# Routed experts on eight cores: shares by way of DRAM, four output banks, another division of the inner blocks

### What is the reference?

```python
x = x + gnn(layernorm(x), x2, adj, ...)          # 4096 x 128, adj 4096 x 4096
x = x + ffn(layernorm(x), ...)                    # top half of the rows by a router
x = x + weights(adj) @ (layernorm(x) @ W + B)
x = x + moe(layernorm(x), ...)

def moe(x, Wg, bg, W1, b1, W2, b2):               # E = 8 experts, top 2, D = 128, H = 512
    gate_scores = x @ Wg.T + bg
    topk_scores, topk_idx = top_k(gate_scores, 2)
    combine = sum(softmax(topk_scores)[..., None] * one_hot(topk_idx, 8), axis=-2)
    out = 0
    for e in range(8):
        h = relu(x @ W1[e].T + b1[e])
        out = out + combine[..., e:e + 1] * (h @ W2[e].T + b2[e])
    return out
```

### What was edited?

The shares no longer go through TensorE: the transposed shares of the eight experts are stored to DRAM (8 x 512) and read back in four transfers, two experts each, spread to all partitions, into buffers of their own. The output banks are 5, 0, 7, 6, 5, 0, 7, 5 by expert, and down(e) waits for combine(e - 3) where it waited for combine(e - 2). Of each expert's inner blocks ScalarE now makes hfull of blocks 2 and 3, and VectorE of 0 and 1. VectorE has a new order of its work from expert 3 on, with the combinations further behind. The tiles of ones and their preparation on GpSimd and ScalarE are gone.

```diff
-    KP = HB - 1
+    KP, HF = HB - 1, HB - 2
...
+        SG = 2
+        shares = [hspare[:, q * SG * CW:(q + 1) * SG * CW] for q in range(E // SG - 1)] + [ms[:, :, :].rearrange("p b c -> p (b c)")]
+        cbs = [shares[e // SG][:, e % SG * CW:(e % SG + 1) * CW] for e in range(E)]
...
+        def low_order(e):
+            return (2, 0, 1) if e == 2 else (0, 1, 2)[:2 if e == E - 1 else KP]
+        def y_bank(e):
+            return bank[(5, 0, 7, 6, 5, 0, 7, 5)[e]]
...
+            sp.wait_ge(cT_ready, 1)
+            sp.dma_start(share_dram[:, :], cTs[0:E, :]).then_inc(share_stored, 16)
+            sp.wait_ge(share_stored, 16)
+            for q in range(E // SG):
+                sp.dma_start(shares[q], share_dram[q * SG:(q + 1) * SG, :].rearrange("e c -> (e c)").partition_broadcast(P)).then_inc(share_in[q], 16)
...
-            place_ones()
...
-            for half, buf in enumerate((outt, x3)):
-                act.wait_ge(ones_placed, half + 1)
-                act.activation(pick[:, half * E // 2:(half + 1) * E // 2, :], buf[:, :, :], ACT.Copy).then_inc(pick_ready, 1)
...
-            def hidden_high(e, blocks=range(KP)):
+            def hidden_high(e, blocks=range(HF)):
...
+            def hidden_late(e, k):
+                h = own_half(e)
+                a, n = cols["moe_b1"][0] + HB * e + k, (HB - HF) * e + k - HF + 1
+                act.wait_ge(up2_done, HB * e + k + 1)
+                if e >= 2:
+                    if k < KP:
+                        act.wait_ge(hlo_ready, KP * (e - 1))
+                    else:
+                        act.wait_ge(hlo_last, e - 1)
                     act.wait_ge(down2_done, e - 1)
+                act.activation(hfull[e % 2][:, k, h], bank[1 + k][:, h], ACT.Relu, bias=wp[:, a:a + 1]).then_inc(hfull_late, 1)
+                act.wait_ge(hfull_late, n)
+                act.activation(hhi[e % 2][:, k, h], hfull[e % 2][:, k, h], ACT.Copy).then_inc(hhi_ready if k < KP else hhi_last, 1)
...
-            for e in range(E):
-                if e:
-                    share(e)
-                if 0 < e < E - 2:
-                    hidden_high(e + 2)
-                if 0 < e < E - 2:
-                    hidden_last(e + 2)
+            hidden_late(2, 2)
+            hidden_late(2, 3)
             act.wait_ge(cT_done, 1)
+            act.activation(cTs[0:E, :], bank[7][0:E, :], ACT.Copy).then_inc(cT_ready, 1)
+            hidden_high(2)
+            for e in range(3, E):
+                hidden_high(e)
+                hidden_late(e, 2)
+                hidden_late(e, 3)
...
-            def hidden_full(e, blocks=range(KP)):
+            def hidden_full(e, blocks=range(HF)):
...
             hidden_full(2)
+            last_low(2)
+            hidden_full(3)
+            last_low(3)
+            hidden_full(4)
             combine(0)
-            hidden_full(3, range(0, 1))
-            last_low(2)
-            hidden_full(3, range(1, KP))
+            last_low(4)
             combine(1)
-            for e in range(2, E):
-                if e + 2 < E:
-                    hidden_full(e + 2)
-                if e + 1 < E:
-                    last_low(e + 1)
-                combine(e)
+            hidden_full(5)
+            combine(2)
+            last_low(5)
+            combine(3)
+            hidden_full(6)
+            combine(4)
+            last_low(6)
+            hidden_full(7)
+            combine(5)
+            last_low(7, 2)
+            last_low(7)
+            combine(6)
+            combine(7)
...
-                pe.matmul(share_bank(e)[:, :], pick[:, e, :], cTs[:, :], start=True, stop=True).then_inc(cb_done, 1)
...
             def expert_down(e):
                 pe.wait_ge(w2_in[e // EG], 32)
-                pe.wait_ge(y_used, e - 1)
...
+                if e == 2:
+                    pe.wait_ge(cT_ready, 1)
+                if e >= 3:
+                    pe.wait_ge(y_used, e - 2)
+                for i, k in enumerate(low_order(e)):
+                    pe.wait_ge(hlo_ready, KP * e + i + 1)
+                    expert_block(e, k, i == 0, False)
...
+            expert_up(3)
+            for e in range(2, E):
+                if 2 < e < E - 1:
+                    expert_up(e + 1)
+                expert_down(e)
```

More of the change, by code:

```diff
@@ L21, in link, with build_program @@
         self.wait()
-def build_program(nc, adj_tiles, x_in, x2_in, wpack_in, rows_in, moe_w1_in, moe_w2_in, sens_dram, parts_dram, out, cols, first_cols, rows):
+def build_program(nc, adj_tiles, x_in, x2_in, wpack_in, rows_in, moe_w1_in, moe_w2_in, sens_dram, parts_dram, share_dram, out, cols, first_cols, rows):
     f32, f32r, bf16 = mybir.dt.float32, mybir.dt.float32r, mybir.dt.bfloat16
@@ L110, in build_program @@
         mparts = under("mparts", [P, 4, CW])
-        pick = under("pick", [P, E, P])
         hT = sb("hT", [P, HB, CW])
@@ L164, in build_program @@
         comb = sb("comb", [P, CT, E])
-        combr = sb("combr", [P, CT, E], f32r)
-        comb2 = sb("comb2", [P, CT, 2 * E])
         first = ExitStack()
@@ L214, in build_program @@
         zlo = sb("zlo", [P, CW], f32r)
-        cTs = sb("cTs", [P, CW], f32r)
+        cTs = sb("cTs", [P, CW])
         w2hi = sb("w2hi", [P, E, HB, D], f32r)
@@ L218, in build_program @@
         cmp = ms[:, 1, 0:15 * T].rearrange("p (s t) -> p s t", s=15)
-        cbs = [ms[:, s, :] for s in range(2)]
+        SG = 2
+        shares = [hspare[:, q * SG * CW:(q + 1) * SG * CW] for q in range(E // SG - 1)] + [ms[:, :, :].rearrange("p b c -> p (b c)")]
+        cbs = [shares[e // SG][:, e % SG * CW:(e % SG + 1) * CW] for e in range(E)]
         gsum = hT[:, HB - 1, :]
@@ L237, in own_half @@
             return HALF[1] if e < 2 else slice(0, CW)
-        def share_bank(e):
-            return bank[7 if e < E - 1 else 1]
+        def low_order(e):
+            return (2, 0, 1) if e == 2 else (0, 1, 2)[:2 if e == E - 1 else KP]
+        def y_bank(e):
+            return bank[(5, 0, 7, 6, 5, 0, 7, 5)[e]]
         def W(name):
@@ L295, in build_program @@
         up_a_done, hfull_a, hhi_a, hlo_a = sem("up_a_done"), sem("hfull_a"), sem("hhi_a"), sem("hlo_a")
-        ones_placed = sem("ones_placed")
-        pick_ready, whi_ready, wlo_ready = sem("pick_ready"), sem("whi_ready"), sem("wlo_ready")
+        whi_ready, wlo_ready = sem("whi_ready"), sem("wlo_ready")
         zhi_ready, zlo_ready, zT2_ready = sem("zhi_ready"), sem("zlo_ready"), sem("zT2_ready")
         gate_done, diff_ready, exp_ready, comb_ready = sem("gate_done"), sem("diff_ready"), sem("exp_ready"), sem("comb_ready")
-        cT_cleared, cT_done, cT_ready, cb_done, cb_ready = sem("cT_cleared"), sem("cT_done"), sem("cT_ready"), sem("cb_done"), sem("cb_ready")
+        cT_done, cT_ready, share_stored = sem("cT_done"), sem("cT_ready"), sem("share_stored")
+        share_in = [sem(f"share_in{q}") for q in range(E // SG)]
         up2_done, hhi_ready, hfull_ready, hlo_ready = sem("up2_done"), sem("hhi_ready"), sem("hfull_ready"), sem("hlo_ready")
-        hfull_last, hhi_last, hlo_last = sem("hfull_last"), sem("hhi_last"), sem("hlo_last")
+        hfull_late, hhi_last, hlo_last = sem("hfull_late"), sem("hhi_last"), sem("hlo_last")
         down2_done, y_used, acc_done = sem("down2_done"), sem("y_used"), sem("acc_done")
@@ L545, in _ @@
             late_scale(NC - 1, NC)
-            def place_ones():
-                pool.memset(cTs[:, :].bitcast(f32), 0.0).then_inc(cT_cleared, 1)
-                pool.wait_ge(xa_used, T)
-                for half, buf in enumerate((outt, x3)):
[L552 to L556, removed]
-            place_ones()
             def first_low(e, k):
@@ L575, in _ @@
                     pool.wait_ge(down2_done, e - 1)
-                for k in range(KP):
-                    pool.wait_ge(hhi_ready, e * KP + k + 1)
+                for i, k in enumerate(low_order(e)):
+                    pool.wait_ge(hhi_ready, e * KP + i + 1)
                     h = own_half(e)
@@ L794, in hidden_high @@
                 for k in blocks:
-                    act.wait_ge(hfull_ready, e * KP + k + 1)
+                    act.wait_ge(hfull_ready, e * HF + k + 1)
                     act.activation(hhi[e % 2][:, k, h], hfull[e % 2][:, k, h], ACT.Copy).then_inc(hhi_ready, 1)
-            def hidden_last(e):
+            def hidden_late(e, k):
                 h = own_half(e)
-                a = cols["moe_b1"][0] + HB * e + KP
-                act.wait_ge(up2_done, HB * (e + 1))
+                a, n = cols["moe_b1"][0] + HB * e + k, (HB - HF) * e + k - HF + 1
+                act.wait_ge(up2_done, HB * e + k + 1)
                 if e >= 2:
-                    act.wait_ge(hlo_last, e - 1)
+                    if k < KP:
+                        act.wait_ge(hlo_ready, KP * (e - 1))
+                    else:
+                        act.wait_ge(hlo_last, e - 1)
                     act.wait_ge(down2_done, e - 1)
[L806 to L815, removed]
```

(95 more changed lines are left out.)

### What did one profiled run look like?

How to read it: one execution, slowest core, us unless ns; L and a number is a source line. 1 busy time by engine, 2 the same in 40 slices (tenths; PEclk the granted TensorE clock), 3 DMA queues, 4 the chain that set the end, 5 groups by cost and what they waited for, 6 DMA issues and landing times.

```text
span 557.3 us, 7163 instructions; the slowest of 8 cores (553.0 to 557.3 us)
## 1 busy us (share of the span) xinstructions
PE 547.5 (98%) x2478; PEld 435.5 (78%) x2478; DVE 407.9 (73%) x776; ACT 346.1 (62%) x510; POOL 186.8 (34%) x175
## 2 busy tenths in 40 slices
PE   8899999999999999999999999999999999999997
PEld 4588878888887888888888888888866665889876
DVE  5565649967778888868786696766559878646897
ACT  3667558866766757756764864455326765728763
POOL 2476659211006032011222110421202341425784
PEclk9999999999999999999999999999999999999999
DMA  8888986898673988996998778795049800950000
GB/s 209 287 298 266 238 309 234 311 311 278 208 277 118 305 281 244 294 326 175 305 297 274 248 275 282 238 270 187 1 144 321 290 1 1 244 210 1 2 1 20
DMA packets 37317, 119.55 MB, mean 215 GB/s; under 512 B 4000, under 2 KB 4768, under 8 KB 37152
## 3 DMA queue, kind: packets, MB, share of 16 engines
q1 hardware_dynamic: 37280, 119.08, 67.3%
HBM read 102.03 MB, written 17.04 MB: 214 GB/s over the span
## 4 chain that ended last, share of the span: by engine, by line
PE 77%; DVE 7%; ACT 5%; DMA 4%; POOL 3%; issue 2%; SPq 1%; ACTq 0%; DVEq 0%; POOLq 0%
PE bank L1334 22%; PE bank L1336 21%; PE bank L1335 21%; PE bank L1417 4%; PE bank L1384 3%; PE bank L1518 3%; DMA raw<-adj_tiles_dram 2%; DMA VM<-x_dram 2%; ACT hT L597 2%; DVE alo L886 1%; ACT ahi L606 1%; PE bank L1374 1%; POOL rs_y L436 1%; DVE XU L1185 1%; DVE hlo L1261 1%
## 5 line engine op out<-in xcount | busy, mean ns | idle before, releaser
L886 DVE TENSOR_TENSOR alo<-raw,ahi 128x1024 fp32r<-128x1024 f32 x127 | 167.0, 1323 | 97.3 <-ACT ahi L606 96.8
L1334 PE MATMUL bank<-ahi,xhi 128*128 128x512 f32 x512 | 202.2, 395 | 3.9 <-DVE alo L886 3.5
L606 ACT ACTIVATE ahi<-raw 128x1024 fp32r<-128x1024 f32 x127 | 133.4, 1056 | 114.5 <-PE bank L1336 105.9
L1335 PE MATMUL bank<-alo,xhi 128*128 128x512 f32 x512 | 199.5, 390 | 0.0
L1336 PE MATMUL bank<-ahi,xlo 128*128 128x512 f32 x512 | 199.4, 389 | 0.0
L1334 PEld LDWEIGHTS bank<-ahi,xhi 128*128 128x128 f32 x512 | 96.1, 188 | 27.1 <-DVE alo L886 5.6
L1336 PEld LDWEIGHTS bank<-ahi,xlo 128*128 128x128 f32 x512 | 96.1, 188 | 20.5
L1335 PEld LDWEIGHTS bank<-alo,xhi 128*128 128x128 f32 x512 | 96.2, 188 | 20.3 <-issue 0.7
L492 POOL TENSOR_SCALAR rs_v<-mv 128x4 f32<-128x4 f32 x7 | 4.2, 607 | 151.4 <-DVE mv L936 151.4
L516 POOL TENSOR_TENSOR phi<-stage,cp 128x512 fp32r<-128x512 f32 x16 | 21.8, 1365 | 86.6 <-DMA stage<-moe_w_dram 86.6
L579 POOL TENSOR_TENSOR hlo<-hfull,hhi 128x512 fp32r<-128x512 f32 (+1 forms) x24 | 31.1, 1325 | 9.6 <-ACT hhi L796 9.6
(11 more groups left out here) (247 smaller groups left out, 814.8 us busy)
## 6 DMA issues: line engine op xcount, KB each, us to landing
raw<-adj_tiles_dram SPq DMA_DIRECT2D x127, 512.0 KB, 6.6
sens<-adj_tiles_dram SPq DMA_DIRECT2D x16, 512.0 KB, 7.3
sens_dram<-sens SPq DMA_DIRECT2D x16, 512.0 KB, 8.9
wt<-sens_dram SPq DMA_DIRECT2D x8, 1024.0 KB, 11.3
stage<-moe_w_dram SPq DMA_DIRECT2D x16, 256.0 KB, 6.5
parts_dram<-phi SPq DMA_DIRECT2D x16, 256.0 KB, 6.8
parts_dram<-plo SPq DMA_DIRECT2D x16, 256.0 KB, 7.7
w1hi<-parts_dram SPq DMA_DIRECT2D x4, 512.0 KB, 20.6
```

The costliest lines, as they stand in the source:

```text
L606: act.activation(ahi[n % R1][:, :], raw[n % A1][:, :], ACT.Copy).then_inc(hi_ready, 1)
L886: dve.tensor_tensor(alo[n % R1][:, :], raw[n % A1][:, :], ahi[n % R1][:, :].bitcast(f32), ALU.subtract).then_inc(lo_ready, 1)
L1334: pe.matmul(dst, whi, mhi, start=start, stop=False)
L1335: pe.matmul(dst, whi, mlo, start=False, stop=False)
```

### How fast was the old version?

| | before |
|---|---|
| time, median of 3 runs | 558.83 us (558.24 to 559.66) |
| profiled execution, its own time | 559.04 us |
| its span, slowest core | 557.3 us (cores 553.0 to 557.3) |
| TensorE busy | 547.5 us, 98% of the span |
| VectorE busy | 407.9 us, 73% |
| ScalarE busy | 346.1 us, 62% |
| GpSimd busy | 186.8 us, 34% |
| granted TensorE clock, 450 to 557 us | 1.0 |

### What happened to the run time?

Change in run time: +0.44%.

| | before | after |
|---|---|---|
| time | 559.25 us (558.24 to 559.85) | 560.65 and 561.93 us |
| ratio after / before, 95% interval | | 1.0044 [1.0027, 1.0060] |
| profiled execution, its own time / slowest span | 559.04 / 557.3 us | 561.93 / 560.2 us |
| TensorE, VectorE, ScalarE, GpSimd busy, slowest core | 547.5, 407.9, 346.1, 186.8 us | 547.6, 405.5, 345.3, 180.0 us |
| expert stage, by core | 51.2 to 51.3 us on all eight | 53.0 us on four, 54.0 to 55.6 us on four |

The kernel became slower by 0.44%, about 2.5 us (0.0044 x 559). Two more executions after the change, at 603 and 604 us with some cores at a clock near 0.9, are disturbed and are left out.

What follows compares the result with a forecast made beforehand. It took VectorE's in-order round trip to ScalarE, not TensorE, to bound the expert stage: cycles of 6.1 + 7.8 + 7.8 + 6.1 us end the path 3.8 us later, tail unchanged. It predicted 562.5 us, 8 in 10 between 559.2 and 565.0.

Steps and rivals of the forecast that it cites:

- The share products and ScalarE's copies go: Expert stage: eight share products of 0.23 us each leave TensorE's chain; gain about 2 us if TensorE stayed full.
- TensorE doesn't stay full: Expert stage: VectorE's round trip to ScalarE makes cycles of 6.1 us, 7.8 with the combination, against TensorE's 5.5 us.
- The sum: VectorE's path from hidden_full(2) to combine(6) ends at 556.1, where the last accumulation ended at 552.3: 3.8 us more.
- the first cycle: Starts with hidden_full(3) near 520.7: hidden_full(2) 0.3 us earlier than 518.03, taking 1.4 us, then last_low(2) 1.5 us.
- The four cycles: From hidden_full(3) to hidden_full(7) on VectorE: 6.1 + 7.8 + 7.8 + 6.1 us, reaching 548.5.
- the last full combination: After hidden_full(7) at 548.5: ScalarE's work ends at 553.1, last_low(7) at 554.6, combine(6) at 556.1.
- The shares should land before the first combination: DRAM store and four reads of shares, 2 MB in all, land before combine(0), near 528, and cost little.
- The other side: Late blocks: ScalarE's work overlaps better, TensorE stays full, share products simply gone: 557.0 us; faster by over 0.3% given 0.14.

### Why was the prediction right, and where a step of it missed?

The main cause of the 0.44% is the new order of VectorE's work. It puts the next expert's bias and Relu (hidden_full(e+1)) behind the low part of the last block (last_low(e)), and that waits for ScalarE's six instructions on expert e, which in turn wait for hidden_full(e). With that interleaving alone put back, the expert stage took 49.0 us where it took 53.0, and the kernel 558.15 us, 0.9983 of the time before. The new division of the blocks takes part: with it alone undone, the stage took 51.1 us and the kernel 558.87 us, 0.9999 of the time before. So the loss needs both, and of the two the order is worth more (4.0 us of stage against 1.9). On top of that, TensorE's clock fell after the gaps that the order opened: in the profiled execution that cost three of eight cores 1.0 to 2.4 us, and on a fourth 2.6 us were lost to it together with a late transfer.

- **The share products and ScalarE's copies go, worth about 2 us if TensorE stays full.** Right. With the earlier interleaving the stage was 49.0 us on the cores that waited for no share, against 51.2 before: 2.2 us.
- **TensorE doesn't stay full: cycles of 6.1, 7.8, 7.8 and 6.1 us on VectorE against 5.5 us on TensorE.** Right, by mechanism and nearly by size: 5.95, 7.24, 7.71 and 6.31 us on a core at full clock. With the division of the blocks undone, which shortens ScalarE's part, they were 6.5 to 6.8 us until expert 6, and the stage 51.1 us; the mechanism follows its terms.
- **The sum: VectorE's path to its last accumulation ends 3.8 us later than before.** This is the step that was mis-sized: at full clock the stage grew by 1.7 us (52.98 against 51.26). The forecast had the first cycle, hidden_full(3), start 0.9 us too late: hidden_full(2) came 0.6 us earlier instead of 0.3, and last_low(2) took 0.69 us instead of 1.46, the mean of the low parts of the last block before. The four cycles were 0.6 us shorter in sum. From hidden_full(7) to the last full combination it took 5.6 us and not 6.1. The mean of 1.46 us was one over instructions with GpSimd at work beside them; where GpSimd stood still the same instruction took 0.68 or 0.69.
- **What the prediction left out: the clock.** It reasoned at one price per product, 0.23 us, and never asked what gaps on TensorE do to that price. After two gaps ahead of the last expert's down products (2.1 and 1.1 us from the start of one product to the start of the next, where a full stream has 0.23), products came every 0.43 us on four of eight cores, and the stage took 54.0 to 55.6 us. With added products in the gaps and nothing else altered it was 53.0 us on all eight. The Trainium skill, "TensorE: Matmul & The Clock Gate", Part 1, says that a gate grants the array 1.2 or 2.4 GHz by how busy it has lately been. The trace agrees: products came 0.43 us apart at a granted clock of 0.50 and 0.23 us apart at 1.00.
- **The shares should land before the first combination and cost little.** Half right. On three of eight cores VectorE waited 0.3 to 1.1 us for them. Reading other data without the store took those waits away and left the ratio to before at 1.0040, so they aren't where the time went. On the core with the longest wait, though, a gap on TensorE was 2.3 us and not 1.1, and there the clock fell once more; how much of that core's loss is wait and how much is clock stays open.
- **The predicted 562.5 us against 560.65 and 561.93.** The total was near for a partly wrong reason: a path over-estimated by about 2 us, and a clock loss of about the same size on some cores, which wasn't foreseen; that the two nearly cancel is luck. With the clock kept up by added products the kernel took 560.58 us, 1.9 us under the forecast.
- **The other side: ScalarE overlaps better, 557.0 us.** TensorE stayed full only with the earlier order, and then the time was 558.15 us, with five of eight cores waiting 0.6 to 1.6 us for the shares.

What stays open: why some cores kept their clock and others lost it through gaps of like length. Cores 1, 4, 5 and 7 show the same gaps at 53.0 us. The earlier division together with the earlier interleaving wasn't tried, nor was that interleaving with a shorter way for the shares.

### What carries over to other kernels?

When an engine works in program order, write down, for each of its instructions, which other engine must have answered and what that engine waited for in turn; if the next item's first step stands behind the answer to the last item's, the round trip is the cycle, whatever the engines' busy shares say. Put the next item's first step ahead of that wait, and freed time on the bottleneck becomes a gain: here the same change went from 1.0044 to 0.9983 of the time by the order alone. Price a new gap on TensorE at more than its length where the clock may fall: here that cost 1.0 to 2.4 us more on three cores and nothing on four. And take prices of VectorE from instructions that had the same neighbours.

### What did the runs show of the hardware?

VectorE's hlo of 128x512 (two inputs in SBUF) has no one price. Over four of these kernels and four cores each it took 0.68 or 0.69 us wherever GpSimd didn't work beside it or did so for less than 0.4 us, and each one that took more, 0.76 to 1.78 us, had GpSimd at work for 0.6 us or longer. The reverse doesn't hold: with the earlier division one of them took 0.69 us though GpSimd worked all along. With VectorE's earlier interleaving the hlo of experts 4 to 6 runs mostly ahead of GpSimd's blocks and takes 0.68 us where it took 1.3 to 1.75. The Trainium skill, "GPSIMD Engine Reference", section 1, Specifications, says that the two engines share their SBUF interfaces and that VectorE's instructions with two SBUF inputs contend; the trace agrees, with 0.68 against up to 1.78 us, as a difference that comes with GpSimd's work and not with each of its instructions. So an order on VectorE also sets the price of its instructions.

TensorE's clock can fall after gaps that look small. Core 2 after the change, the gap of 2.3 us (start to start) ahead of down(3) (timeline; start, duration), where the granted clock between 529 and 531 us is 0.50, so 1.2 GHz and not 2.4:

```profile
525.34 0.39 PE L1328 MATMUL bank<-zhi,w1lo 128*128 128x512 f32 x1
527.63 0.47 PE L1326 MATMUL bank<-hhi,w2hi 128*128 128x512 f32 x1 [1.90 <-issue]
527.94 0.39 PE L1327 MATMUL bank<-hlo,w2hi 128*128 128x512 f32 x1
528.17 0.56 PE L1328 MATMUL bank<-hhi,w2lo 128*128 128x512 f32 x1
528.53 0.63 PE L1326 MATMUL bank<-hhi,w2hi 128*128 128x512 f32 x1
528.96 0.63 PE L1327 MATMUL bank<-hlo,w2hi 128*128 128x512 f32 x1
...
531.09 0.63 PE L1326 MATMUL bank<-hhi,w2hi 128*128 128x512 f32 x1
531.51 0.46 PE L1327 MATMUL bank<-hlo,w2hi 128*128 128x512 f32 x1
531.81 0.40 PE L1328 MATMUL bank<-hhi,w2lo 128*128 128x512 f32 x1
```

The first products after the gap still come 0.23 to 0.36 us apart, the later ones 0.43; from 531.5 on it is 0.23 to 0.30 again. Seven products at 0.43 instead of 0.23 are 1.4 us (7 x 0.20), and this core's hidden_full(5) starts 1.5 us later into the stage than that of the other cores.
